# A fused attention and channel-mix layer on eight cores: the first key step moved ahead of the output projection

## The edit

On TensorE the first key step of the next block (`qk_step(it + 1, 0, 1)`) is issued before the eight output projection groups and no longer after them. VectorE's rope of that step and POOL's sum of it move to the matching places: before the bias adds and their statistics, and before the rstd and residual adds. ScalarE and the DMA queues keep their order.

```diff
@@ program_tensor
             qk_step(it + 1, 0, 0)
+            qk_step(it + 1, 0, 1)
             if att:
                 for j in range(8):
                     wo_group(it, j)
-            qk_step(it + 1, 0, 1)
@@ program_vector
             rope(it + 1, 0, 0)
+            rope(it + 1, 0, 1)
             if att:
                 for j in range(8):
                     wo_bias(it, j)
                     if j >= 4:
                         stats_w(it, j - 4)
-            rope(it + 1, 0, 1)
             if att:
                 stats_y(it, 0)
                 stats_y(it, 1)
@@ program_gpsimd
             rope_sum(it + 1, 0, 0)
+            rope_sum(it + 1, 0, 1)
             if att:
                 rstd_pair("w", it, 0)
                 add_x(it, 0)
...
                 rstd_pair("y", it, 0)
                 add_x(it, 3)
-            rope_sum(it + 1, 0, 1)
             if att:
                 rstd_pair("y", it, 1)
```

## What the kernel has to compute

```python
def _L0_attn_ref(hidden_state, Wq, bq, Wk, bk, Wv, bv, Wo, bo):
    q = _rope(hidden_state @ Wq.T + bq)      # rope over all 1024 features, halves 0..511 and 512..1023
    k = _rope(hidden_state @ Wk.T + bk)
    v = hidden_state @ Wv.T + bv
    out = _banded_attention(split(q), split(k), split(v), WINDOW)   # 16 heads, window 512
    return out.transpose(0, 2, 1, 3).reshape(B, S, D) @ Wo.T + bo

def _reference_tuple_inner(x, W_r, W_k, W_v, mu_r, mu_k):
    xr = mu_r * x + (1.0 - mu_r) * x_prev    # x_prev: x one position earlier
    xk = mu_k * x + (1.0 - mu_k) * x_prev
    r = jax.nn.sigmoid(xr @ W_r.T)
    return r * (jnp.square(jax.nn.relu(xk @ W_k.T)) @ W_v.T)

x = x + _layernorm(_L0_attn_ref(_layernorm(x), ...))                # x: 32 x 2048 x 1024, float32
x = x + _layernorm(_L0_ffn_ref(_layernorm(x), ...))
```

## The kernel as it stood

| | |
|---|---|
| time, median of 3 runs | 2462.53 us (2453.68 to 2467.48) |
| profiled execution, its own time | 2458.24 us |
| its span, slowest core (core 1) | 2456.7 us |
| spans of the eight cores | 2435.1 to 2456.7 us |
| mean granted TensorE clock of the cores | 0.932 to 0.940 |
| PE busy | 2043.8 us (83%) |
| DVE busy | 1533.3 us (62%) |
| ACT busy | 1223.3 us (50%) |
| POOL busy | 722.4 us (29%) |
| chain that ended last, by engine | PE 57%, POOL 11%, DVE 9%, DMA 9%, ACT 8% |

### One profiled run, no edit

The page is one execution under the profiler, slowest core; times in us unless marked ns, Lnnn a source line. Parts: engine busy times, 40 slices in busy tenths (PEclk is TensorE's granted clock), DMA queues, the critical chain, the costliest instruction groups (busy, mean ns, idle before and its releaser), DMA issues.

```text
span 2456.7 us, 37472 instructions; the slowest of 8 cores (2435.1 to 2456.7 us)
## 1 busy us (share of the span) xinstructions
PE 2043.8 (83%) x13456; PEld 876.0 (36%) x13456; DVE 1533.3 (62%) x2826; ACT 1223.3 (50%) x1453; POOL 722.4 (29%) x932
## 2 busy tenths in 40 slices
PE   2627798988979798898989889897989889798957
PEld 0213343433434343343433334343433334343323
DVE  1424666666766676676667667666676667666454
ACT  2321654727454572746535273654726364562733
POOL 1423215151331515033151503215151422415021
PEclk9758999999989999999989999999999999999978
DMA  9894555465556556555656665555566655565331
GB/s 231 282 309 144 148 164 146 142 165 147 148 156 179 151 145 189 130 147 157 165 146 159 184 144 149 139 163 148 142 183 157 160 153 149 156 157 150 97 93 60
DMA packets 302753, 388.95 MB, mean 158 GB/s; under 512 B 215792, under 2 KB 215920, under 8 KB 298992
## 3 DMA queue, kind: packets, MB, share of 16 engines
q1 hardware_dynamic: 285296, 323.64, 49.1%
q10 hardware_dynamic: 17280, 62.92, 8.5%
HBM read 292.11 MB, written 44.04 MB: 137 GB/s over the span
## 4 chain that ended last, share of the span: by engine, by line
PE 57%; POOL 11%; DVE 9%; DMA 9%; ACT 8%; issue 4%; SPq 2%; DVEq 0%; POOLq 0%; ACTq 0%
PE pj L587 10%; PE pj L610 9%; PE pj L563 9%; PE av L542 6%; PE pj L631 5%; POOL yb L1163 5%; PE sA L496 5%; PE sB L524 3%; PE sA L524 3%; ACT P L975 3%; ACT oa L1031 3%; DVE P L778 3%; PE sB L496 2%; DMA xs<-x 2%; PE sA L462 2%
## 5 line engine op out<-in xcount | busy, mean ns | idle before, releaser
L975 ACT ACTIVATE P<-sB,small 128x1024 bf16<-128x1024 f32 (+1 forms) x304 | 324.9, 1069 | 156.2 <-PE sB L524 155.5
L975 ACT ACTIVATE P<-sA,small 128x1024 bf16<-128x1024 f32 (+2 forms) x304 | 311.5, 1025 | 127.8 <-PE sA L524 121.8
L1131 POOL TENSOR_SCALAR small<-small 128x1 f32<-128x1 f32 x128 | 36.5, 285 | 1090.7 <-DVE small L728 1090.7
L496 PE MATMUL sA<-hfm,ring 128*128 128x512 bf16 x960 | 243.4, 412 | 86.5 <-DVE P L778 86.5
L563 PE MATMUL pj<-xk,ring 128*128 128x512 bf16 x1024 | 256.2, 392 | 67.3 <-DVE xk L853 67.3
L587 PE MATMUL pj<-ring,xr 128*128 128x512 bf16 x1024 | 265.8, 393 | 47.7 <-DVE xr L853 47.7
L496 PE MATMUL sB<-hfm,ring 128*128 128x512 bf16 x960 | 234.9, 401 | 41.5 <-DVE P L778 41.5
L542 PE MATMUL av<-vx,P 128*128 128x65 bf16 x4480 | 187.5, 197 | 76.5 <-DVE P L804 76.1
L610 PE MATMUL pj<-res,kact 128*128 128x512 bf16 x1024 | 249.5, 379 | 0.0
L1002 ACT ACTIVATE yb<-yb,small 128x1024 f32<-128x1024 f32 x64 | 76.0, 1234 | 338.8 <-POOL small L1145 338.8
L1031 ACT ACTIVATE oa<-h2T,small 128x512 f32<-128x512 bf16 x256 | 175.9, 719 | 131.8 <-DMA h2T<-ht 107.7
(11 more groups left out here) (81 smaller groups left out, 2941.2 us busy)
## 6 DMA issues: line engine op xcount, KB each, us to landing
xs<-x SPq DMA_DIRECT2D x126, 512.0 KB, 4.3
ring<-wk_bf SPq DMA_DIRECT2D x64, 512.0 KB, 5.1
ring<-wr_bf SPq DMA_DIRECT2D x64, 512.0 KB, 5.3
out<-yb SPq DMA_DIRECT2D x64, 512.0 KB, 6.5
ring<-wk_bf ACTq DMA_DIRECT2D x60, 512.0 KB, 6.1
ring<-wv_bf SPq DMA_DIRECT2D x30, 512.0 KB, 6.6
ring<-wq_bf SPq DMA_DIRECT2D x30, 512.0 KB, 7.1
ring<-wq_bf ACTq DMA_DIRECT2D x30, 512.0 KB, 6.2
```

Source lines behind the costliest of these rows:

```text
L496: m = e.matmul(sS[wi][:, BS * half:BS * (half + 1)], t[:, o:o + 128], hfm[:, BS * ci:BS * (ci + 1)], start=ci == 0, stop=ci == 7)
L975: e.activation(out=view(buf, BS * s + qlo, [[2560, 2], [1, BS - qlo]]), in_=view(sS[i % 2], qlo, [[BS, 2], [1, BS - qlo]]), func=AF.Exp, s ...
```

## A guess before measuring

The prediction took a chain across engines, not one engine, to bound the block handover. Plus 15 us over fifteen handovers, minus 12 us of hidden store waits, gave near plus 3 us: 2465 us, between 2441 and 2488.

## Timing with the edit

New time over old: 1.0079, so slower.

The changed kernel takes 2483.53 us (median of 6 runs, 2473.37 to 2487.94) against 2464.52 us for the kernel before (median of 6 runs, 2453.68 to 2586.29): a ratio of 1.0079, 95% interval 1.0053 to 1.0104. It is slower by 19 us, inside the range of the prediction, near its upper end. Executions that fell into a slower state, over 1.5% above the fastest of their kernel, as that of 2586.29 us did, are left out of every ratio and of the experiments' medians. The profiled execution took 2482.6 us; its slowest core is core 3.

What follows compares the result with a forecast made beforehand.

Steps and rivals of the forecast that it cites:

- The freed POOL: End of the handover: without the first key sum (2.50 us) on POOL, the last statistics start 2.47 us earlier.
- The key step: Start of the handover: the first key step on TensorE delays all eight output projection groups and the chain by about 3.5 us.
- Net plus 1.0 us: Per handover where TensorE paces the chain: delay against relief leaves plus 1.0 us, plus 15 us over fifteen handovers.
- Later bias adds: Bias adds waited 17.1 us for the previous block's store; a later projection hides about two thirds, minus 12 us.
- The sum of plus 3 us: Whole kernel: plus 15 us over fifteen handovers and minus 12 us of store waits, near plus 3 us: 2465 us.
- The slower way: Third query step: a longer TensorE wait ahead slows it; half of 2.9 us reaching the chain per handover gives about 2487 us.

## Afterwards

### Why the prediction came out as it did

The prediction was 2465 us, a loss of about 3 us, in a range of 2441 to 2488, with a chance of 0.30 for slower by over 0.5%. The kernel took 2483.5 us, 0.79% slower. The main cause of the measured loss is TensorE's clock: in the changed kernel two unchanged waits of TensorE in the attention rounds behind the handover (2.5 us ahead of the first key group of the channel mix, 3.0 us ahead of its first gate group) are followed by half clock more often (113 of 160 against 74), and of the 1.6 us that an iteration with five key slots loses, 1.1 arise from its round 1 on, where nothing was changed, and 0.5 ahead of that. With these two waits filled with idle matmuls in both kernels only 0.06 of the 1.1 us were left, and the changed kernel was 3 to 7.5 us slower (2445.3 against 2437.8 us). So some two thirds of the 19 us, about 13, are the clock's in the rounds; by the times of the filled pair it would be 11 to 16, but that pair is not clean, since the fill also made one step in the handover of the kernel before 0.6 us longer. The rest is what the late projection leaves.

That the time lies inside the range is in part luck: the upper end was set by another mechanism than the one that took the time there.

The steps, as the prediction had them:

- *The freed POOL brings the last statistics 2.47 us forward.* Right. From the statistics of the second residual sum to those of the fourth the stretch shrank from 10.69 to 8.15 us in one handover, by 2.54 us. Over all handovers it is 2.81 us, a little more than forecast. With POOL's sum put back behind the adds the last rstd came 2.80 us later and the kernel took 2516.6 us.
- *The key step delays the whole chain by about 3.5 us.* Right: 3.45 us at the projection's first matmul, 3.29 us at its first rstd. With three quarters of the key step's matmuls left out the projection began 2.6 us earlier and the kernel took 2445.2 us, less than before.
- *Net plus 1.0 us at each handover, 15 us in all.* Half of it: the last rstd of the handover comes 0.46 us late, some 7 us in all, and the first scores of the next block are on time (60.84 us behind the start of the value projection against 60.82).
- *Later bias adds hide two thirds of the 17.1 us of waiting for the store, minus 12 us.* This step failed. The waits did nearly vanish (2.6 us are left on the core that had 17.1), but the first rstd moved by 3.29 us where the projection moved by 3.45, so only 0.16 us a handover, 2 us in all, reached the chain; on that core alone it is 0.17 us. A total of waits on a line was taken for time on the path.
- *The sum of plus 3 us.* It came out 16 us too low. Two terms were wrong the same way: the store gave 2 us and not 12, and the half clock in the rounds, some 13 us, was a term that the sum did not have at all. The relief on POOL, about 5 us larger in all than forecast (2.81 against 2.47 us at fifteen handovers), made up for part of it.
- *The slower way: a longer wait ahead of the third query step, half clock in it, 2487 us.* The time was near, the place was wrong. That wait did grow, from 2.93 to 6.38 us in one handover, and over all handovers the step took 6.06 us in place of 4.50. But the kernel before had paid for half clock at three steps, and the other two got shorter: the key step behind it, which no longer waits, took 3.62 us in place of 4.80, and the last query step 4.07 in place of 4.51. So the first scores came no later, and the half clock that cost time was the one in rounds 1 and 3.

What the prediction did not see in the handover: with POOL freed and the chain late, the transposing DMAs became the last to end. Where the first exp of a block had waited for the scores, it now waits for the scaled copies behind the last transposes, 0.7 us later than before (62.1 against 61.4 us), 0.47 us of which are left at the start of the second round.

Why the same waits are followed by half clock more often after the change is a matter of where they fall in time. In each core's records the granted clock changes only on an even grid of times. Over six kernels without filled waits, a first key group that started in the last four tenths between two times of the grid had half clock about it in 136 of 138 cases, one between two and five tenths in 9 of 208; for the first gate groups other tenths decide as sharply. In the kernel before 15 of 80 first key groups started in those last four tenths, in the changed one 38. With the shares that the five other kernels show, the places of the changed kernel's waits would give 110 spells in 160 waits, and 113 were counted. In its trace waits of the same 2.50 us are followed by 1.89 us or by 1.04 us for four matmuls.

What stays open is why the change moved the places this way. A plain shift of the exps by 0.54 us in the old order gave 84 of 160, one of 1.72 us gave 93; the new order on TensorE with a later end of the handover gave 41. Neither the new order nor a shift of that size accounts for 113 by itself, so what a given shift costs had to be measured.

### What to carry to other kernels

When work is moved ahead of a chain, price the delay of the chain and the relief at its end on the same chain, row by row; the total of a wait on one line is not what its removal returns (on the core with 17.1 us of such waits 14.5 us went, and about 2 us were gained). Then look, in the stages that were not touched, at each regular wait of the matmul engine that is followed by dense work: where the clock sometimes falls behind it, a small shift upstream can cost more there than at the place of the change, or give time back, and idle matmuls put into the wait may take that away (here 2437.8 us for the kernel before, ratio 0.9916). Two versions are compared best with such waits filled in both.

### What the runs showed of the hardware

The granted clock fell to half behind waits as short as 2.5 us, in 24 of 80 cases before and in 50 of 80 after, with waits of the same length, and a fall lasted 3.4 or 6.8 us. Whether it fell went with the place of the wait in time (136 of 138 first key groups in one part of the clock's grid, 9 of 208 in another). The Trainium skill's page "TensorE: Matmul & The Clock Gate", section "Part 1: The HAM clock gate", says that this clock has two levels, 1.2 and 2.4 GHz, and that activity releases the higher one; the trace agrees, with granted shares of 0.5 or 1.0 in all but 4 of 726 records of the changed kernel (0.81 in these), and with a full clock in all 160 cases of the kernel before once its waits were filled.
